# Last attention row's normalising and quantising moved from feed-forward slots 1 to 9 to slots 44 to 52, with the activation table loaded at entry

## Chip, cores and metric

One Trainium2 chip, all 8 NeuronCores, the same program on each; every core works on its own two of the 16 sequences. The metric is the device time of the slowest core in microseconds (us). In what follows PE is the tensor engine (PEld its weight loads), DVE the vector engine, ACT the scalar engine, POOL GpSimd and SP the queue that issues most DMAs.

## What is computed

One transformer layer: attention (softmax over the query axis), a residual and layer norm, then a quantised feed-forward layer with a depthwise convolution and SiLU, again with a residual and layer norm. X is 16 x 2048 x 1024, the hidden width is 4096.

```python
def bit_linear(x, w):        # act_quant: per token 127/max|x|; weight_quant: to -1, 0, 1
    xq = x + stop_gradient(act_quant(x) - x)
    wq = w + stop_gradient(weight_quant(w) - w)
    return einsum('bsd,hd->bsh', xq, wq)

x = layernorm(x + attention(x, Wq, bq, Wk, bk, Wv, bv))
h = bit_linear(x, w1)
h = depthwise_conv1d(h, conv_w, conv_b)      # 3 taps along the sequence
h = silu(h)
x = layernorm(x + bit_linear(h, w2))
```

## The kernel before

Each core has 4096 tokens, 32 rows of 128 (NR = 32, 16 rows a sequence). The kernel has two stages, each written as five programs, one an engine, that meet at semaphores; the order on each engine is the order in its program.

**Attention** goes through the rows with a counter I from 0 to 32. When row g has its attention values, `residual_stats(g)` (DVE) adds the residual into the tile XS and takes its statistics, `row_scalars(g)` (POOL) makes mean and scale, `norm_row(g)` (ACT, L1121) normalises XS in place, and `quantise_row(g)` (DVE) finds the row's largest magnitude (L816), clips it (L819), takes the reciprocal (L824) and writes the int8 tile XQ8 (L828); `xq_to_bf16(g)` (ACT, L1129) turns it into bf16. POOL stores the normalised row (`store_xln`, L1305) and the quantised one (`store_xq`, L1310) to DRAM. XS and XQ have two buffers each, by the row's parity. The maxima of 16 rows at a time are turned round by a matmul with the identity (`turn_maxima`, L488), copied by ACT (`maxima_out`, L1135) and stored (`store_maxima`). All rows but the last, row 31, are finished inside the attention loop; row 31 is finished inside the first slots of the next stage.

**Feed-forward** has chunks of 512 tokens (NC = 8 chunks, c) and 32 groups of hidden columns a chunk (s), together NS = 256 groups. The loop is over slots n, the same on all engines. Slot n has

- PE: `w1_group(n)`, 8 matmuls (L613), which waits for the dequantised group n-3 (`hs_done`), and from slot 43 on `w2_step` (L672), 8 matmuls for step k = n-43. Tile t of a chunk takes 8 steps, so tile 0 ends in slot 50.
- DVE: `dequant(n)` (L916), the running maximum and minimum of group n-2 (`maxmin`, L944 and L946), `right_tap(n-1)` (L925), and from slot 41 on `quantise` (L1000) of step n-41. From slot 51 on, in 4 slots of 8, half a tile's residual (L1014) or its statistics (L1023).
- ACT: `centre_tap(n)` (L1182), `left_scale(n)` (L1190), `silu(n-1)` (L1202) and from slot 41 on `to_bf16` (L1211) of step n-41, which frees PE's step two slots later.
- POOL: `edge(n)` (L1337), `carry(n-1)` (L1343) and `left_add(n-1)` (L1351).

The chain of one group is matmul, L916, L1182 and L1190, L1351, L925, L1202, L944 and L946, across PE, DVE, ACT, POOL, DVE, ACT and DVE. A group's statistics are complete 32 slots on; slots 35 to 40 make the scales of chunk 0 (`scales_at`, on PE, DVE and ACT).

Row 31 and the rest of what is left over stand in these slots:

```python
            if n == 2:                       # DVE
                quantise_row(NR - 1)
            if n == 1:                       # ACT; n == 4: xq_to_bf16, n == 7: maxima_out(1, B[0])
                norm_row(NR - 1)
            if n == 6:                       # PE
                turn_maxima(1, B[0])
```

POOL stores the normalised row in slot 2, the maxima in slot 8 and the quantised row in slot 9. On SP the residual tiles F_xt0 to F_xt3 of the first four tiles are loaded (`load_residual`, L390) after all of row 31 is stored, since F_xt0 lies where XS0 was, F_xt1 where XS1 was, and F_xt3 where XQ0 and XQ1 were. `load_tokens(c)` (L381, L383) loads a chunk's tokens, transposed, and its maxima.

## Time and profile before

| | |
|---|---|
| median of 3 runs | 1511.26 us (1510.2 to 1511.67) |
| time of the profiled execution | 1514.22 us |
| its span, slowest core (4) | 1512.7 us |
| spans of the other cores | 1499.4 to 1510.4 us |
| mean granted clock, core 4 | 0.978 of full speed |
| busy on core 4 | PE 1427.1 (94%), DVE 1160.7 (77%), ACT 956.0 (63%), POOL 654.2 us (43%) |

The profile is of one execution, on its slowest core. Times in it count from the core's first instruction. The attention stage ends at about 553 us, the first feed-forward matmul starts at 560.37 us. A busy PE is not PE at its peak: its clock is granted at one of two levels, 1.2 and 2.4 GHz, and the share granted is shown for a stretch. An instruction's row gives its start, its duration, and in square brackets the idle time before it with what ended it. Two rows of one engine may overlap a little, since an engine takes up the next instruction before the last has drained.

### The profile page before, as it was taken

What the parts mean: (1) busy time and instruction counts of PE and PEld (TensorE: products, weight loads), DVE (VectorE), ACT (ScalarE), POOL (GpSimd) and SP (SyncE); (2) the same over time, 40 slices, a digit from 0 to 9 for tenths busy, and PEclk for the clock granted to TensorE, in tenths of its full rate; (3) what the DMA queues carried; (4) which work ended last, traced back from release to release, by engine and by line L of the source; (5) the groups of instructions that cost most, each with busy time, mean ns of one, the idle gap of its engine ahead of it and who ended that gap; (6) DMA issues with size and microseconds to landing.
All of it is one profiled execution on the core that took longest, in us unless ns stands there. A gap on an engine that the chain in (4) does not pass through costs nothing.

```text
span 1512.7 us, 28953 instructions; the slowest of 8 cores (1499.4 to 1512.7 us)
## 1 busy us (share of the span) xinstructions
PE 1427.1 (94%) x7226; PEld 658.2 (44%) x7226; DVE 1160.7 (77%) x2088; ACT 956.0 (63%) x1427; POOL 654.2 (43%) x1068
## 2 busy tenths in 40 slices
PE   6899999999999977779999999999999999999996
PEld 2444444444444533224444444444444444444444
DVE  1047766738877857889898898898899899898853
ACT  0125544426776537877777777777777777777642
POOL 7001112101112227876665665565656566545311
PEclk9899999999999889999999999999999999999998
DMA  9976888847777782010021021021031030010111
GB/s 130 162 201 208 240 264 252 269 135 236 241 269 256 258 225 84 1 36 1 29 63 57 29 74 47 29 78 43 29 80 41 29 92 29 29 57 29 56 70 43
DMA packets 83669, 170.29 MB, mean 113 GB/s; under 512 B 39040, under 2 KB 41376, under 8 KB 83504
## 3 DMA queue, kind: packets, MB, share of 16 engines
q1 hardware_dynamic: 67056, 128.57, 27.2%
q0 software_dynamic: 16448, 39.87, 11.1%
q8 instruction: 60, 0.98, 0.3%
q14 instruction: 105, 0.86, 0.2%
HBM read 132.72 MB, written 41.96 MB: 115 GB/s over the span
## 4 chain that ended last, share of the span: by engine, by line
PE 75%; DMA 7%; DVE 7%; issue 5%; ACT 3%; POOL 1%; DVEq 1%; SPq 0%; ACTq 0%; POOLq 0%
PE scores L672 27%; PE bank L613 25%; PE scores L476 6%; PE bank L452 5%; PE bank L501 5%; PE bank L440 4%; DMA STA<-w1t 3%; DMA STA<-w2t 2%; DVE F_y L925 2%; ACT F_g L1202 2%; DMA WqB<-wq 1%; DVE misc L816 1%; DMA s_xln<-XS 1%; DMA F_xq<-s_xq 1%; DVE V L724 1%
## 5 line engine op out<-in xcount | busy, mean ns | idle before, releaser
L613 PE MATMUL bank<-F_xq,W1q 128*128 128x512 bf16 (+1 forms) x2048 | 489.2, 383 | 26.5 <-DVE F_hs L916 18.9
L672 PE MATMUL scores<-W2q,F_g 128*128 128x512 fp8e4 x1984 | 463.8, 379 | 4.7 <-ACT F_g L1211 4.7
L1351 POOL TENSOR_TENSOR F_y<-F_y,F_z 128x512 f32<-128x512 f32 (+1 forms) x256 | 349.0, 1363 | 252.0 <-ACT F_z L1190 251.8
L613 PEld LDWEIGHTS bank<-F_xq,W1q 128*128 128x128 fp8e4 x2048 | 199.8, 99 | 281.6 <-issue 54.0
L672 PEld LDWEIGHTS scores<-W2q,F_g 128*128 128x128 bf16 x1984 | 193.7, 98 | 240.4 <-issue 8.1
L1182 ACT ACTIVATE F_y<-F_hs,cols 128x512 f32<-128x512 f32 x256 | 184.4, 720 | 157.0 <-DVE F_hs L916 140.3
L916 DVE TENSOR_TENSOR F_hs<-bank,F_m 128x512 f32<-128x512 f32 (+1 forms) x256 | 175.1, 684 | 67.4 <-PE bank L613 56.8
L1202 ACT ACTIVATE F_g<-F_y,cols 128x512 bf16<-128x512 f32 x256 | 183.9, 719 | 36.6 <-DVE F_y L925 35.3
L925 DVE SCALAR_TENSOR_TENSOR F_y<-F_hs,cols,F_y 128x512 f32<-128x512 f32 (+1 forms) x256 | 191.4, 747 | 1.8 <-POOL F_y L1351 1.6
L1000 DVE TENSOR_TENSOR F_u<-F_g,F_sbc 128x512 int8<-128x512 bf16 x256 | 190.5, 748 | 2.1 <-ACT F_sbc L1218 2.1
L1211 ACT CAST F_g<-F_u 128x512 bf16<-128x512 int8 x256 | 154.6, 605 | 47.1 <-DVE F_u L1000 46.8
L1190 ACT ACTIVATE F_z<-F_hs,cols 128x512 f32<-128x512 f32 x256 | 180.9, 707 | 0.0
L944 DVE TENSOR_TENSOR F_Mx<-F_Mx,F_g 128x512 bf16<-128x512 bf16 x240 | 115.6, 482 | 19.1 <-ACT F_g L1202 18.9
L476 PE MATMUL scores<-XT,UT 128*128 128x512 bf16 (+3 forms) x640 | 128.6, 354 | 1.0 <-issue 1.0
L440 PE MATMUL bank<-WvT,XT 128*128 128x512 bf16 x512 | 115.7, 379 | 7.4 <-ACT UT L1103 7.3
L452 PE MATMUL bank<-XT,GM 128*128 128x512 bf16 x512 | 118.4, 386 | 1.7 <-DVE keyb L761 1.5
L1103 ACT ACTIVATE UT<-bank,cvec 128x512 bf16<-128x512 f32 x64 | 43.3, 685 | 103.7 <-PE bank L452 103.5
L1291 POOL TENSOR_SCALAR ve<-mv 128x1 f32<-128x1 f32 x32 | 7.6, 236 | 232.2 <-DVE mv L808 232.2
L946 DVE TENSOR_TENSOR F_Mn<-F_Mn,F_g 128x512 bf16<-128x512 bf16 x240 | 104.2, 434 | 0.0
L1343 POOL COPY carries<-F_hs 128x2 f32<-128x2 f32 x224 | 75.0, 335 | 66.6 <-DVE F_hs L916 63.4
L476 PEld LDWEIGHTS scores<-XT,UT 128*128 128x128 bf16 x640 | 60.3, 99 | 62.2 <-issue 6.3
L1337 POOL COPY F_hs<-carries 128x2 f32<-128x2 f32 x256 | 81.1, 317 | 1.1 <-DVE F_y L925 0.9
(135 smaller groups left out, 1387.0 us busy)
## 6 DMA issues: line engine op xcount, KB each, us to landing
STA<-w1t SPq DMA_DIRECT2D x64, 512.0 KB, 6.9
STA<-w2t SPq DMA_DIRECT2D x48, 512.0 KB, 6.6
XS<-x SPq DMA_DIRECT2D x32, 512.0 KB, 4.2
s_xln<-XS POOLq DMA_DIRECT2D x32, 512.0 KB, 6.2
F_xt<-s_xln SPq DMA_DIRECT2D x32, 512.0 KB, 3.4
out<-F_xt SPq DMA_DIRECT2D x31, 512.0 KB, 2.6
XT<-xt POOLq DMA_DIRECT2D x32, 256.0 KB, 16.6
s_xq<-XQ POOLq DMA_DIRECT2D x32, 256.0 KB, 6.2
```

The lines of the kernel that those rows point to most:

```text
L440: mm = pe.matmul(out=B[6 + h][:], lhsT=XT[:, t, e8, :], rhs=WvT[:, e8, h * 512:(h + 1) * 512], start=(e8 == 0), stop=(e8 == ECH - 1))
L452: mm = pe.matmul(out=B[6 + i % 2][:], lhsT=GM[:, e8, f * 128:(f + 1) * 128], rhs=XT[:, 4 * g:4 * g + 4, e8, :], start=(e8 == 0), stop=(e8 ...
L476: mm = pe.matmul(out=B[ci][:, 0:n * 128], lhsT=UT[g // 4 % 2][:, f, t % 4 * 128: (t % 4 + 1) * 128], rhs=XT[:, a:a + n, f, :], start=(f == ...
L613: mm = pe.matmul(out=B[4 + (n + 2) % 3][:, 0:w], lhsT=W1q[:, e8, s * 128:(s + 1) * 128], rhs=F_xq[c % 2][:, e8, 512 - w:512], start=(e8 == ...
L672: mm = pe.matmul(out=B[2 * (j % 2) + h][:], lhsT=F_g[:, grow(c, cs), t * 128:(t + 1) * 128], rhs=W2q[:, cs, h * 512:(h + 1) * 512], start= ...
L916: dve.tensor_tensor(out=F_hs[n % 3][:, 2:2 + w], in0=B[4 + (n + 2) % 3][:, 0:w], in1=F_m1[c % 2][:, 0:w], op=ALU.mult).then_inc(hs_done, 1)
L925: dve.scalar_tensor_tensor(out=y, in0=F_hs[n % 3][:, 2:2 + z], scalar=w2c[:, s:s + 1], in1=y, op0=ALU.mult, op1=ALU.add).then_inc(tap2_don ...
L1000: dve.tensor_tensor(out=F_u8[q % 3][:], in0=F_g[:, r:r + 4, t0:t0 + 128], in1=F_sbc[c % 2][:, t0:t0 + 128].unsqueeze(1) .to_broadcast([128 ...
L1182: act.activation(out=F_y[n % 3][:], in_=F_hs[n % 3][:, 1:513], func=AF.Identity, scale=w1c[:, s:s + 1]).then_inc(tap1_done, 1)
L1190: act.activation(out=F_z[n % 2][:], in_=F_hs[n % 3][:, 0:512], func=AF.Identity, scale=w0c[:, s:s + 1]).then_inc(z_done, 1)
L1202: act.activation(out=F_g[:, grow(c, s), :], in_=F_y[n % 3][:], func=AF.Silu, bias=cbc[:, s:s + 1], scale=1.0).then_inc(g_done, 1)
L1351: pool.tensor_tensor(out=y, in0=y, in1=F_z[n % 2][:, a:512], op=ALU.add).then_inc(tap0_done, 1)
```

## The change

Row 31's steps move to slots 44 to 52: normalising (ACT) to 44, the first part of the quantising, a new `row_maximum`, (DVE) to 46, its second part, `scale_row`, to 48; the matmul that turns the maxima (PE, now in bank 7 of PSUM instead of bank 0) to 48, their copy (ACT) to 49, the bf16 copy of the row (ACT) to 50; the stores (POOL) to 46, 50 and 52. The residual loads on SP are split: tiles 0 and 2 before the slots, tiles 1 and 3 after the load of chunk 2's tokens. A wait of the first `w2_step` on the copied maxima goes, and PE's `max_transposes` of chunk 1 (slot 67) gets it. ACT runs one Silu on one column into the scratch tile `prod` before its first slot.

```diff
--- before.py
+++ after.py
@@ -249,6 +249,7 @@
     wtern_done = signal("wtern_done"); taps_done = signal("taps_done")
     xq0_in = signal("xq0_in"); m10_in = signal("m10_in"); h0_mm = signal("h0_mm")
     carry_zero = signal("carry_zero"); h0_done = signal("h0_done")
+    silu_ready = signal("silu_ready")
     xq_in = signals("xq_in", 2); m1_in = signals("m1_in", 2)
     w1_mm = signal("w1_mm"); hs_done = signal("hs_done")
     edge_done = signal("edge_done"); carry_done = signal("carry_done")
@@ -408,16 +409,27 @@
 
         load_tokens(0)
         load_tokens(1)
-        sp.wait_ge(wtern_done, 64)
-        sp.wait_ge(xqm_done, NR)
-        for p in range(2):
-            sp.wait_ge(xq_stored[p], 16 * NR // 2)
-            sp.wait_ge(xln_stored[p], 16 * NR // 2)
-        for j in range(NXT):
-            load_residual(j)
+        def early_residuals():
+            sp.wait_ge(wtern_done, 64)
+            sp.wait_ge(xqm_done, NR - 1)
+            sp.wait_ge(xln_stored[0], 16 * NR // 2)
+            load_residual(0)
+            load_residual(2)
+
+        def late_residuals():
+            sp.wait_ge(xqm_done, NR)
+            for p in range(2):
+                sp.wait_ge(xq_stored[p], 16 * NR // 2)
+            sp.wait_ge(xln_stored[1], 16 * NR // 2)
+            load_residual(1)
+            load_residual(3)
+
+        early_residuals()
         for c in range(NC + 2):
             if 1 <= c < NC - 1:
                 load_tokens(c + 1)
+            if c == 1:
+                late_residuals()
             for j in range(max(0, 4 * c - 6), min(NTILE, 4 * c - 2)):
                 if j == NTILE - 1:
                     store_last()
@@ -620,6 +632,8 @@
             pe.wait_ge(A_done, c + 1)
             if c:
                 pe.wait_ge(sbc_done, c)
+            if c == 1:
+                pe.wait_ge(m1t_done, 2)
             for j in range(4):
                 mm = pe.transpose(out=X7[:, j * 128:(j + 1) * 128],
                                   in_=F_A[:, j * 128:(j + 1) * 128],
@@ -662,8 +676,6 @@
             if kk == 0:
                 if j >= 2:
                     pe.wait_ge(res_done, 2 * (j - 1))
-                else:
-                    pe.wait_ge(m1t_done, 2)
             if j == NTILE - 1:
                 last_columns(c, t, kk)
                 return
@@ -680,8 +692,9 @@
         for n in range(NSLOT):
             if n < NS:
                 w1_group(n)
-            if n == 6:
-                turn_maxima(1, B[0])
+            if n == 48:
+                pe.wait_ge(sbc_done, 1)
+                turn_maxima(1, B[7])
             step = w2_step_of(n)
             if step:
                 w2_step(*step)
@@ -808,7 +821,7 @@
             dve.bn_aggr(out=mv[g % 2][:], in_=bst[:].rearrange("p a b -> p (a b)")
                         ).then_inc(amv_done, 1)
 
-        def quantise_row(g):
+        def row_maximum(g):
             xs = XS[g % 2]
             dve.wait_ge(ln_done, g + 1)
             if g:
@@ -822,6 +835,9 @@
             if g:
                 dve.wait_ge(xqm_done, g)
             dve.reciprocal(out=mc(R1), in_=m1ct[:, g:g + 1]).then_inc(r1_done, 1)
+
+        def scale_row(g):
+            xs = XS[g % 2]
             dve.wait_ge(r1_done, g + 1)
             if g:
                 dve.wait_ge(xqbf_done, g)
@@ -894,7 +910,8 @@
             if I < NT:
                 absum(4 * I + 2)
             if I >= 2:
-                quantise_row(I - 2)
+                row_maximum(I - 2)
+                scale_row(I - 2)
             if NT <= I < NR:
                 ternarise(4 * I)
                 ternarise(4 * I + 1)
@@ -1073,8 +1090,10 @@
             c = scales_at(n, 5)
             if c is not None:
                 token_scales(c)
-            if n == 2:
-                quantise_row(NR - 1)
+            if n == 46:
+                row_maximum(NR - 1)
+            if n == 48:
+                scale_row(NR - 1)
             for h in range(2):
                 j = tile_at(n, h)
                 if j is not None and j < NTILE - 1:
@@ -1224,6 +1243,9 @@
                            scale=F_rs[j % 2][:, 0:1], bias=F_nm[j % 2][:, 0:1]
                            ).then_inc(y_done, 1)
 
+        act.wait_ge(ksum_done, 2)
+        act.activation(out=prod[:, 0:1], in_=cvec[:, 0:1], func=AF.Silu
+                       ).then_inc(silu_ready, 1)
         act.wait_ge(taps_done, 3)
         for n in range(NSLOT):
             if n < NS:
@@ -1234,12 +1256,12 @@
             step = w2_step_of(n + 2)
             if step:
                 to_bf16(*step)
-            if n == 1:
+            if n == 44:
                 norm_row(NR - 1)
-            if n == 4:
+            if n == 49:
+                maxima_out(1, B[7])
+            if n == 50:
                 xq_to_bf16(NR - 1)
-            if n == 7:
-                maxima_out(1, B[0])
             c = scales_at(n, 8)
             if c is not None:
                 copy_scales(c)
@@ -1377,11 +1399,12 @@
             if 1 <= n <= NS:
                 left_add(n - 1)
             if n == 2:
+                store_xq(NR - 2)
+            if n == 46:
                 store_xln(NR - 1)
-                store_xq(NR - 2)
-            if n == 8:
+            if n == 50:
                 store_maxima(1)
-            if n == 9:
+            if n == 52:
                 store_xq(NR - 1)
             j = tile_at(n, 5)
             if j is not None:
```

How it moves instructions, with the numbers of the lines in either file. DVE before, slots 2 and 3 (XS_102 is row 31, XQ_105 its int8 tile):

```order
L916 TENSOR_TENSOR F_hs_119<-bank,F_m_0_153 128x512 [waits w1_mm]
L925 SCALAR_TENSOR_TENSOR F_y_121<-F_hs_118,cols,F_y_121 128x512 [waits tap0_done]
L816 TENSOR_REDUCE misc<-XS_102 128x1 [waits ln_done,m1c_done]
L819 TENSOR_SCALAR m1ct<-misc 128x1 [waits m1_done]
L824 RECIPROCAL misc<-m1ct 128x1 [waits m1c_done,xqm_done]
L828 TENSOR_SCALAR XQ_105<-XS_102,misc 128x1024 [waits r1_done,xqbf_done]
L916 TENSOR_TENSOR F_hs_117<-bank,F_m_0_153 128x512 [waits w1_mm,tap2_done,z_done,carry_done]
```

DVE in the change, from slot 46's `quantise` to slot 49's `dequant`:

```order
L1017 TENSOR_TENSOR F_u_2_132<-F_g,F_sbc_125 128x512 [waits gq_done]
L829 TENSOR_REDUCE misc<-XS_102 128x1 [waits ln_done,m1c_done]
L832 TENSOR_SCALAR m1ct<-misc 128x1 [waits m1_done]
L837 RECIPROCAL misc<-m1ct 128x1 [waits m1c_done,xqm_done]
L933 TENSOR_TENSOR F_hs_119<-bank,F_m_1_154 128x512 [waits w1_mm,tap2_done,z_done,carry_done]
...
L1017 TENSOR_TENSOR F_u_1_131<-F_g,F_sbc_125 128x512 [waits gq_done]
L844 TENSOR_SCALAR XQ_105<-XS_102,misc 128x1024 [waits r1_done,xqbf_done]
L933 TENSOR_TENSOR F_hs_118<-bank,F_m_1_154 128x512 [waits w1_mm,tap2_done,z_done,carry_done]
```

The four instructions have left the place ahead of the fourth `dequant`; three of them now stand between slot 46's `quantise` and slot 47's `dequant`, and the fourth ahead of slot 49's. PE in the change, slot 48:

```order
L625 MATMUL bank<-F_xq_149,W1q 128x512 [waits hs_done]
L625 MATMUL bank<-F_xq_149,W1q 128x512 x7
L500 MATMUL bank<-iden_f,m1ct 16x128 [waits sbc_done,m1c_done]
L684 MATMUL scores<-W2q,F_g 128x512 [waits gq_done]
L684 MATMUL scores<-W2q,F_g 128x512 x7
```

The turning matmul stands between the w1 group and the w2 step of slot 48, and waits for the clipped maximum of slot 46 (`m1c_done`); before, it stood between two w1 groups. ACT in the change, its entry to the feed-forward slots (F_hs_117 is group 0):

```order
L1247 ACTIVATE prod<-cvec 128x1 [waits ksum_done]
L1201 ACTIVATE F_y_120<-F_hs_117,cols 128x512 [waits taps_done,hs_done,edge_done]
L1209 ACTIVATE F_z_123<-F_hs_117,cols 128x512
L1201 ACTIVATE F_y_121<-F_hs_118,cols 128x512 [waits hs_done,edge_done]
L1209 ACTIVATE F_z_127<-F_hs_118,cols 128x512
L1221 ACTIVATE F_g<-F_y_120,cols 128x512 [waits tap2_done,pv_mm]
```

The first row is new; the rest stood so before.

## Rows read from the trace of the kernel before

**Rows 1.** The page: shares of the chain that ended last, by engine.

```profile
PE 75%; DMA 7%; DVE 7%; issue 5%; ACT 3%; POOL 1%; DVEq 1%; SPq 0%; ACTq 0%; POOLq 0%
```

**Rows 2.** Busy us of PE, PEld, DVE, ACT, POOL; clock; DMA; GB/s.

```profile
586.00:640.00 54.00, 40.68 (x174) 15.27 (x173) 43.71 (x86) 43.56 (x65) 45.01 (x66) 1.00 0.12 45
684.00:711.00 27.00, 27.00 (x127) 12.25 (x125) 27.00 (x42) 21.00 (x34) 16.35 (x24) 1.00 0.00 1
```

**Rows 3.** Timeline of DVE, slots 2 to 11: L925 and row 31.

```profile
570.33 0.75 DVE L925 SCALAR_TENSOR_TENSOR F_y<-F_hs,cols,F_y 128x512 f32<-128x512 f32 x1 [1.16 <-POOL F_y L1351]
572.15 1.22 DVE L816 TENSOR_REDUCE misc<-XS 128x1 f32<-128x1024 f32 x1 [1.08 <-ACT XS L1121]
...
574.14 1.80 DVE L828 TENSOR_SCALAR XQ<-XS,misc 128x1024 int8<-128x1024 f32 x1 [0.17 <-DVE misc L824]
...
577.14 0.74 DVE L925 SCALAR_TENSOR_TENSOR F_y<-F_hs,cols,F_y 128x512 f32<-128x512 f32 x1
...
595.99 0.74 DVE L925 SCALAR_TENSOR_TENSOR F_y<-F_hs,cols,F_y 128x512 f32<-128x512 f32 x1
...
598.46 0.75 DVE L925 SCALAR_TENSOR_TENSOR F_y<-F_hs,cols,F_y 128x512 f32<-128x512 f32 x1
```

**Rows 4.** Timeline of ACT, slots 1 to 7: what goes from there.

```profile
568.84 1.28 ACT L1202 ACT_TABLE_LOAD   x1
...
570.76 1.23 ACT L1121 ACTIVATE XS<-XS,nm,rs 128x1024 f32<-128x1024 f32 x1
...
581.50 1.03 ACT L1129 CAST XQ<-XQ 128x1024 bf16<-128x1024 int8 x1
...
589.66 0.24 ACT L1135 COPY m1t<-scores 16x128 f32<-16x128 f32 x1
```

**Rows 5.** Timeline of PE: slot 6, and the w2 steps of 43, 44, 48, 52.

```profile
580.20 0.61 PE L488 MATMUL scores<-iden_f,m1ct 128*16 128x128 f32 x2
...
679.68 1.89 PE L672 MATMUL scores<-W2q,F_g 128*128 128x512 fp8e4 x8 [1.93 <-ACT F_g L1211]
...
683.66 1.89 PE L672 MATMUL scores<-W2q,F_g 128*128 128x512 fp8e4 x8 [0.37 <-ACT F_g L1211]
...
697.47 1.89 PE L672 MATMUL scores<-W2q,F_g 128*128 128x512 fp8e4 x8
...
711.28 1.89 PE L672 MATMUL scores<-W2q,F_g 128*128 128x512 fp8e4 x8
```

**Rows 6.** Timeline of ACT: `to_bf16` in slots 48, 49 and 50.

```profile
702.79 0.62 ACT L1211 CAST F_g<-F_u 128x512 bf16<-128x512 int8 x1 [0.96 <-DVE F_u L1000]
...
705.36 0.60 ACT L1211 CAST F_g<-F_u 128x512 bf16<-128x512 int8 x1
...
709.43 0.62 ACT L1211 CAST F_g<-F_u 128x512 bf16<-128x512 int8 x1 [0.97 <-DVE F_u L1000]
```

**Rows 7.** Timeline of DVE: `quantise` in slots 46 and 47, `dequant` in 56.

```profile
694.31 1.76 DVE L1000 TENSOR_TENSOR F_u<-F_g,F_sbc 128x512 int8<-128x512 bf16 x1
...
697.92 0.68 DVE L1000 TENSOR_TENSOR F_u<-F_g,F_sbc 128x512 int8<-128x512 bf16 x1
...
725.57 0.69 DVE L916 TENSOR_TENSOR F_hs<-bank,F_m 128x512 f32<-128x512 f32 x1 [0.71 <-PE bank L613]
```

**Rows 8.** Timeline of POOL: `left_add` of slot 47.

```profile
694.25 1.27 POOL L1351 TENSOR_TENSOR F_y<-F_y,F_z 128x512 f32<-128x512 f32 x1 [0.49 <-ACT F_z L1190]
```

**Rows 9.** Timeline of PE: the longest idle stretch of slot 35.

```profile
654.36 0.59 PE L624 MATMUL bank<-iden_bf,F_A 128*128 128x128 bf16 x4 [2.61 <-DVE F_A L954]
```

**Rows 10.** As rows 2: the clock after that stretch, and in slot 43.

```profile
654.30:657.00 2.70, 2.64 (x10) 1.29 (x11) 2.70 (x3) 1.01 (x2) 1.54 (x3) 0.50 0.05 14
...
680.00:683.00 3.00, 3.00 (x16) 1.27 (x13) 3.00 (x5) 1.67 (x4) 2.35 (x4) 1.00 0.00 0
```

**Rows 11.** DMA issues of the page: KB each, median us to landing.

```profile
F_xt<-s_xln SPq DMA_DIRECT2D x32, 512.0 KB, 3.4
...
s_xq<-XQ POOLq DMA_DIRECT2D x32, 256.0 KB, 6.2
```

## Prediction

> **What bounds the kernel now.** I read the chain that ended last first, then the busy times by stage, then the timelines of the engines at the two places of the change. The chain lies on PE for 75% of the span [rows 1], but this is an average over two unlike stages of the feed-forward. In slots 6 to 27 (586 to 640 us) no engine is full: of 54.0 us PE is busy 40.7, DVE 43.7, ACT 43.6, POOL 45.0 [rows 2]. What limits there is the loop right_tap, silu, maxmin, right_tap between DVE and ACT; one turn of it is the time from one right_tap to the next, 598.46 - 595.99 = 2.47 us, so I take 2.48 a slot [rows 3]. An instruction put into that loop lengthens it by its full duration. From slot 44 on PE is busy 27.0 of 27.0 us [rows 2], and a slot costs (711.28 - 697.47) / 4 = 3.45 us of 16 matmuls [rows 5]. What only delays DVE or ACT there costs nothing, as long as PE's next operand still comes in time. But DVE is busy 27.0 of 27.0 us too: it has fallen behind in slots 35 to 43, PE's last wait is the 0.37 us before the w2 step of slot 44 [rows 5], and DVE does not sit idle waiting for PE until slot 56 [rows 7]. So the slots that receive row 31 are just those in which DVE has the least to spare. Both halves of the change have to be priced.
>
> **Front: what slots 1 to 9 give back.** From the right_tap in slot 2 to the one in slot 10 pass 595.99 - 570.33 = 25.66 us [rows 3]; eight turns of 2.48 would be 19.84. The excess is 5.8 us, of which 577.14 - 570.33 - 2.48 = 4.3 us lie in one slot. There ACT loads the activation table (1.28) and normalises row 31 (1.23) [rows 4], and then DVE reduces and scales it: 574.14 - 572.15 + 1.80 = 3.8 us, with nothing else between [rows 3]. The rest comes with the bf16 copy (1.03) and the copy of the maxima (0.24) on ACT [rows 4]. All of it goes from there. Their plain sum is 1.28 + 1.23 + 3.8 + 1.03 + 0.24 = 7.6 us, the upper bound of the gain; some ran beside other work, so I take what the slots lost, 5.8 us. The lower bound is the 4.3 of the one slot. What is late next there is the loop itself at 2.48; PE needs 3.45 / 2 = 1.73 for a w1 group at full clock, and has three groups done in advance, so it does not take over.
>
> The table load moves to ACT's entry, where ACT has no work between the last bf16 copy of attention and the first centre_tap: 0, hidden by the load of the first tokens and the first matmuls. If that cover were gone, it would cost 1.28 [rows 4]. The stores on POOL and the split residual loads on SP: 0 here. The early two (tiles 0 and 2) can only be issued behind both token loads of the same queue, so they do not compete with the first one.
>
> **Back: what slots 44 to 52 charge.** I follow the delay from engine to engine against the times of before.
> 1. ACT, slot 44: norm_row, 1.23 [rows 4]. It holds up centre_tap, silu and to_bf16 of slot 45 by about 1.1. DVE's maxmin of slot 46 needs that silu: DVE is 1.0 late.
> 2. DVE, slot 46: reduce, clip and reciprocal before dequant(47). From the reduce to the last piece were 574.14 - 572.15 = 1.99 with the wait before it [rows 3]; the next dequant needs no such wait, so 1.8. DVE is now 2.8 late.
> 3. PE, slot 48: the turning matmul waits for the clipped maximum. Quantise of slot 46 ended at 694.31 + 1.76 = 696.07 [rows 7]; 1.0 later, plus 1.5 for reduce and clip, it is there at 698.5. PE would have started the w2 step at 697.47 [rows 5]. It waits 1.2, and the matmul takes 0.6 [rows 5]: PE is 1.8 late. No buffer hides this matmul, since PE is full; 0.6 is the least that the move can cost.
> 4. Slot 48's quantise and to_bf16 feed the w2 step of slot 50, at 711.28 - 2 x 3.45 = 704.38; the cast ended at 702.79 + 0.62 = 703.41 [rows 5, 6], a margin of 1.0. DVE is 2.8 late, PE 1.8: the margin is just used up. I count 0.2.
> 5. DVE, slot 48: the scaling, issued behind quantise. It took 1.80 at 574.14 [rows 3], where the row of quantise shows both 1.76 beside a left_add and 0.68 without one [rows 7, 8]. I take 0.7, since in my walk the left_add of that slot is over by then, and keep 1.8 for the range. DVE is 3.5 late. Slot 49's margin, (711.28 - 3.45) - (705.36 + 0.60) = 1.9, plus PE's own 2.0, holds. Slot 50's is 711.28 - (709.43 + 0.62) = 1.2 [rows 5, 6]; 1.2 + 2.0 - 3.5 = -0.3. PE is 2.3 late.
> 6. ACT, slots 49 and 50: copies of 0.24 and 1.03 [rows 4]. By slot 51 the margins have grown past 2 us, so 0. Behind it stand only to_bf16 of slot 51 and later; POOL's store waits for it, and with it POOL's next edge, by less than one slot.
>
> The sum of the back is 2.3 us. The least is 0.6 (the matmul alone); the most, all of it in the path, is 1.23 + 1.99 + 1.80 + 1.03 + 0.24 + 0.6 = 6.9 us. I take 2.3, since the two waits that it names come out of the rows' own margins.
>
> On the scaling in point 5 the Trainium skill (GPSIMD Engine Reference, Specifications) says that GpSimd and the vector engine share their SBUF interfaces and contend when DVE's instruction is in a two-port mode or has two SBUF inputs. By the row alone, 0.7, the back is 2.3; by that rule the scaling would meet a left_add in most slots and take 1.8, and the back would be 3.4. The two durations of quantise agree with the rule.
>
> **The late loads.** SP waits for row 31's last store before it loads tiles 1 and 3, and the stores of results stand behind it. Stored in slot 52, some 6.2 us to land, 3.4 us for the load [rows 11]: about 3 slots, so slot 55 to 56. Tile 1 is needed in slot 59, tile 0's result is stored in slot 58. Cost 0; if more than 10 us late, DVE would stand still by the excess.
>
> **Sum.** 5.8 - 2.3 = 3.5 us gained. The profiled execution took 1514.2 us and would take 1510.7. It lies 3 us over the median of the runs, 1511.3; from there 1507.8 us. A difference of 0.2%, or 3.0 us, is about what a measurement of this kernel can tell from no change, so the forecast lies close above that line.
>
> **Rivals.**
> - Hidden. The shift on ACT in slot 44 changes where DVE meets POOL, quantise takes 0.68 in every slot instead of every second, and DVE regains 1.1 in each; only the matmul and some wait remain, 0.8 us. For it: slot 47's quantise took 0.68. Against: slot 46's took 1.76 [rows 7], and long and short take turns from slot 43 to slot 50. Time 1511.3 - 5.0 = 1506.3. Chance 0.2.
> - Exposed. The scaling meets a left_add, the bf16 copy on ACT meets the residual slots 51 and 52, and the back costs 5.3: net 0.5, 1510.8 us. For it: DVE full, and tile 0's residual comes right behind. Chance 0.23.
> - The table is loaded again at the first silu, as it would be if another function took it out in between: 1.3 less gained, 1509.1. Against: in the trace the other functions of the slots run behind the one load of rows 4. Chance 0.03.
> - Slower: the clock falls in slot 48. The idle stretch of 2.61 us before 654.36 was followed by a granted clock of 0.50 (1.2 GHz), while the 1.93 us before the w2 step of slot 43 left 1.00 (2.4 GHz) [rows 5, 9, 10]. If the wait for the clipped maximum comes to over 2.6 us, PE goes on at half clock in a stage that it bounds, and each us of that costs 0.5. With the whole back in the path, 6.9, and 5 us at half clock, 2.5, the kernel would lose 9.4 against 5.8: 1511.3 + 3.6 = 1514.9. Against: my wait is 1.2. Chance 0.04. The Trainium skill (TensorE: Matmul & The Clock Gate, What's actually happening) has the same two levels and an idle array falling to the lower; these rows agree.
>
> **How the numbers follow.** The forecast has 0.5, with its own range of 1506.5 to 1509.5; some seven tenths of it lie beyond the 3.0 us. Faster: 0.36 of the forecast and 0.2 of the hidden case, 0.56. Slower: the clock and the worst of the exposed case, 0.06. Within 0.2%: the rest, 0.38. The range reaches from a gain of 6 us (hidden, with a little more than 5.8 given back) to none: 1505.3 to 1511.0.
>
> **What would show it.** In the changed profile the table load stands before the first centre_tap, and right_taps of slots 2 to 10 lie 2.5 us apart, 19.8 us in all; if they still take over 22, the front is wrong. The w2 step of slot 48 has the turning matmul and a wait of about 1.2 before it, that of slot 50 or 52 one of some tenths; the distance from the w2 step of slot 44 to that of slot 60 grows by 2.3 over 16 x 3.45. A clock of 0.5 there, or an idle DVE before the first residual of tile 1, would make the prediction wrong; so would a back of under 1 or over 4 us in its size.

## The result, and the profile after

The changed kernel took 1505.12 us (median of 6 runs, 1503.15 to 1583.49), the kernel before 1510.73 us beside it on the same chip (median of 6, 1507.72 to 1512.13). The ratio is 0.9957, with a 95% interval of 0.9944 to 0.997: faster, by a few tenths of a per cent, and clear of the noise. In some executions of either kernel the cores of one die run at a lower granted clock and take 20 us and more longer, as in the 1583.49; they count in the medians and not in the ratios. The forecast was a gain of 3.5 us; by the medians it is 5.6 us, and the time lies 0.2 us below the low end of the range. The forecast counted from 1511.3 us, and the kernel before took 0.6 less beside the change, so that much of the distance between 1507.8 and 1505.12 comes from the base.

The profiled execution took 1503.15 us (span 1501.6 us on core 7, the slowest; granted clock 0.982). The chain that ended last in the changed kernel, by engine, has the shape of before [rows 1]:

```profile
PE 75%; DMA 7%; DVE 7%; issue 5%; ACT 3%; POOL 1%; DVEq 1%; SPq 0%; ACTq 0%; POOLq 0%
```

Such shares cannot show a gain of 0.4%. So the stages have to be measured one by one, and on all cores: each core enters the feed-forward at another moment, as attention ends (its first matmul starts between 542 and 579 us in the profiles here), while the whole feed-forward agrees to about 1 us from core to core.

**The front.** DVE of the changed kernel, core 7: the right_taps of slots 2, 10 and 11.

```profile
563.31 0.78 DVE L942 SCALAR_TENSOR_TENSOR F_y<-F_hs,cols,F_y 128x512 f32<-128x512 f32 x1 [0.64 <-POOL F_y L1373]
...
583.48 0.74 DVE L942 SCALAR_TENSOR_TENSOR F_y<-F_hs,cols,F_y 128x512 f32<-128x512 f32 x1
...
585.96 0.75 DVE L942 SCALAR_TENSOR_TENSOR F_y<-F_hs,cols,F_y 128x512 f32<-128x512 f32 x1
```

From slot 2 to slot 10 pass 583.48 - 563.31 = 20.17 us, where it was 25.66 [rows 3], and one turn of the loop is 2.48. The table load that stood in slot 1 [rows 4] now stands ahead of the first centre_tap, and ACT waits 4.56 us behind it for DVE's first result. ACT of the changed kernel, core 7, its entry, and norm_row of slot 44:

```profile
552.41 1.28 ACT L1247 ACT_TABLE_LOAD   x1
553.71 0.20 ACT L1247 ACTIVATE prod<-cvec 128x1 f32<-128x1 f32 x1
558.47 0.72 ACT L1201 ACTIVATE F_y<-F_hs,cols 128x512 f32<-128x512 f32 x1 [4.56 <-DVE F_hs L933]
...
676.87 1.24 ACT L1140 ACTIVATE XS<-XS,nm,rs 128x1024 f32<-128x1024 f32 x1
```

**The back.** PE of the changed kernel, core 7: the w2 step of slot 44; the w1 group, the turning matmul and the w2 step of slot 48; the w2 steps of slots 49, 50, 52 and 60.

```profile
671.36 1.89 PE L684 MATMUL scores<-W2q,F_g 128*128 128x512 fp8e4 x8
...
683.45 1.89 PE L625 MATMUL bank<-F_xq,W1q 128*128 128x512 bf16 x8
685.38 0.38 PE L500 MATMUL bank<-iden_f,m1ct 128*16 128x128 f32 x2
685.69 1.90 PE L684 MATMUL scores<-W2q,F_g 128*128 128x512 fp8e4 x8
...
689.21 1.89 PE L684 MATMUL scores<-W2q,F_g 128*128 128x512 fp8e4 x8
...
693.29 1.89 PE L684 MATMUL scores<-W2q,F_g 128*128 128x512 fp8e4 x8 [0.46 <-ACT F_g L1230]
...
700.19 1.89 PE L684 MATMUL scores<-W2q,F_g 128*128 128x512 fp8e4 x8
...
727.82 1.89 PE L684 MATMUL scores<-W2q,F_g 128*128 128x512 fp8e4 x8
```

Four slots before the turning matmul took 697.47 - 683.66 = 13.81 us [rows 5]; here they take 685.69 - 671.36 = 14.33, so PE is 0.52 late. Slot 50 adds 693.29 - 689.21 - 3.45 = 0.63, with a wait of 0.46 for the cast. From slot 50 to 52 pass 6.90, and from 44 to 60 in all 56.46, against 16 x 3.45 = 55.2: the back costs 1.2 us on this core. The window of slots 44 to 51 on the same core, columns as in rows 2:

```profile
672.00:699.00 27.00, 26.50 (x123) 11.65 (x122) 26.22 (x42) 19.76 (x32) 15.92 (x24) 1.00 0.06 21
```

PE stands still 0.5 of 27.0 us, and the clock is granted in full. DVE, too, is idle for 0.8 us, in the stage in which it had no idle time before [rows 2]. DVE of the changed kernel, core 7, slots 45 to 48:

```profile
678.56 0.68 DVE L1017 TENSOR_TENSOR F_u<-F_g,F_sbc 128x512 int8<-128x512 bf16 x1
...
680.19 0.84 DVE L961 TENSOR_TENSOR F_Mx<-F_Mx,F_g 128x512 bf16<-128x512 bf16 x1 [0.35 <-ACT F_g L1221]
...
681.95 1.89 DVE L1017 TENSOR_TENSOR F_u<-F_g,F_sbc 128x512 int8<-128x512 bf16 x1
683.77 1.21 DVE L829 TENSOR_REDUCE misc<-XS 128x1 f32<-128x1024 f32 x1
...
690.66 1.77 DVE L1017 TENSOR_TENSOR F_u<-F_g,F_sbc 128x512 int8<-128x512 bf16 x1
692.36 0.74 DVE L844 TENSOR_SCALAR XQ<-XS,misc 128x1024 int8<-128x1024 f32 x1
```

**Core 0 differs.** DVE's maxmin and quantise of slot 46 on that core, then PE's w2 step of slot 47, the turning matmul and the w2 step of slot 48:

```profile
677.29 0.84 DVE L961 TENSOR_TENSOR F_Mx<-F_Mx,F_g 128x512 bf16<-128x512 bf16 x1 [0.79 <-ACT F_g L1221]
...
679.05 1.89 DVE L1017 TENSOR_TENSOR F_u<-F_g,F_sbc 128x512 int8<-128x512 bf16 x1
...
677.94 1.89 PE L684 MATMUL scores<-W2q,F_g 128*128 128x512 fp8e4 x8
...
682.48 0.38 PE L500 MATMUL bank<-iden_f,m1ct 128*16 128x128 f32 x2 [0.92 <-DVE m1ct L832]
682.79 1.90 PE L684 MATMUL scores<-W2q,F_g 128*128 128x512 fp8e4 x8
```

Here PE waits 0.92 us for the clipped maximum, the w2 step starts 682.79 - 677.94 - 3.45 = 1.40 late, and the whole back costs 2.1 us. What tells the cores apart lies earlier. PE's clock falls in the slots of the scales, where PE has idle stretches [rows 9, 10], and not at the same moment on every core. Ten us from the right_tap of slot 37 on, cores 0, 7 and 6, and DVE's dequant of slot 40 on core 7:

```profile
649.12:659.12 10.00, 6.84 (x22) 2.68 (x23) 8.97 (x18) 6.67 (x11) 6.45 (x9) 0.83 0.01 2
651.53:661.53 10.00, 6.83 (x17) 2.59 (x18) 8.27 (x17) 5.73 (x10) 6.03 (x9) 0.66 0.00 0
642.71:652.71 10.00, 6.85 (x30) 3.13 (x31) 8.87 (x18) 6.86 (x11) 6.45 (x9) 1.00 0.01 2
...
660.47 0.69 DVE L933 TENSOR_TENSOR F_hs<-bank,F_m 128x512 f32<-128x512 f32 x1 [1.05 <-PE bank L625]
```

The granted clock is 0.83, 0.66 and 1.00. With 0.66 PE spends longer at its lower level, and DVE's dequant waits 1.05 us for it; on core 0 that dequant has no wait. By this clock all cores of the changed kernel fall into three kinds (distances in us; "over" is against 13.81 + 6.90):

| clock over these 10 us | cores, two executions | right_tap of slot 10 to w2 of 44 | w2 44 to 50, over | sum from right_tap of slot 10 to w2 of 60 |
|---|---|---|---|---|
| 0.83 | 0, 4; 1, 2, 4 | 86.4 to 86.5 | 2.1 | 143.8 |
| 0.66 | 1, 2, 3, 5, 7; 3, 5, 6, 7 | 87.8 to 87.9 | 1.2 | 144.3 |
| 1.00 | 6; 0 | 87.5 | 0.4; 1.05 | 143.1; 143.8 |

So the back does not have one price. A core whose PE is late into slot 44 has less left to lose behind it, and the sum over slots 10 to 60 differs much less than its parts. The kernel before has four cores at 0.83 (87.7 us to the w2 step of slot 44) and four at 0.66 (88.3), with a sum of 142.95 and 143.5: over slots 10 to 60 the change costs 0.8 us on both of these kinds. No run set the clock, so that it is what parts the cores is read from these rows and not tested.

**By stage, mean of all cores.** The same distances, read off each core's timelines and averaged over the 8 cores, whatever their kind (us; rt is a right_tap, w2 a w2 step, numbers are slots; the end is the core's span):

| kernel | rt 2 to rt 10 | rt 10 to w2 44 | w2 44 to 48 | 48 to 50 | 50 to 52 | 52 to 60 | first rt to end |
|---|---|---|---|---|---|---|---|
| before | 25.89 | 87.98 | 13.81 | 6.90 | 6.91 | 27.63 | 945.15 |
| changed | 20.14 | 87.46 | 14.53 | 7.51 | 6.91 | 27.62 | 939.97 |
| difference | -5.75 | -0.52 | +0.72 | +0.61 | 0 | 0 | -5.18 |

The forecast's sum was -5.8 + 2.3 = -3.5. The front came as forecast, the back cost 1.3 on the mean, and 0.5 was gained in slots 10 to 44, where the forecast had nothing. The last 0.2 is scattered over the rest.

### The profile page after: what moved, and what is told of

It reads as the page before. It is cut to its first block, busy times and chain, and to the rows that moved or that the text cites. A ratio compares the mean times of both kernels' runs of the same rounds, so it can differ in the third digit from the quotient of the medians.

```text
span 1501.6 us, 28956 instructions; the slowest of 8 cores (1491.1 to 1501.6 us)
## 1 busy us (share of the span) xinstructions
PE 1421.9 (95%) x7226; PEld 656.9 (44%) x7226; DVE 1160.7 (77%) x2088; ACT 958.0 (64%) x1428; POOL 657.2 (44%) x1068
## 4 chain that ended last, share of the span: by engine, by line
PE 75%; DMA 7%; DVE 7%; issue 5%; ACT 3%; POOL 1%; DVEq 1%; SPq 0%; ACTq 0%; POOLq 0%
PE scores L684 27%; PE bank L625 24%; PE scores L488 6%; PE bank L513 5%; PE bank L464 5%; PE bank L452 5%; DMA STA<-w2t 2%; DMA STA<-w1t 2%; DVE F_y L942 2%; ACT F_g L1221 2%; DMA WkB<-wk 1%; DVE misc L829 1%; DMA F_xq<-s_xq 1%; DVE F_u L1017 1%; DMA s_xln<-XS 1%
## 5 line engine op out<-in xcount | busy, mean ns | idle before, releaser
L1359 POOL COPY F_hs<-carries 128x2 f32<-128x2 f32 x256 | 85.1, 333 | 0.2 <-issue 0.2
```

## The experiments

Theory A: the three terms of that table are all there is, and each belongs to one piece of the change. The rival B: the front gave more than it seems, or something outside the feed-forward moved, and the back cost what was forecast. The last column of the table tells them apart; the time of the slowest core is less sharp, since it holds the moment at which that core's attention ends, and several ratios below have wide intervals.

### Both kernels again

No edit. The changed kernel:

> The changed kernel once more, for the size of the effect. Theory (the gain lies in the feed-forward stage alone): from the first right_tap to the end of the span 945.2 us before become 940.0 on every core, and the time falls by 5.2 us, 0.35%. Rival (attention is faster too, 2 to 3 us of the first measurement): the first feed-forward matmul starts earlier than in the kernel before as a mean over the cores, and the time falls by over 7 us.

Measured: 1507.08 us, median of 12 runs, against 1512.62 (35 runs), ratio 0.9946 (0.9909 to 0.9984). By stage: 20.16, 87.28, 14.64, 7.59, 6.90, 27.63; first right_tap to end 939.84. The kernel before:

> The kernel before, unedited, for a second set of eight cores. Theory (the 1.0 us less between the right_taps of slots 34 and 36, seen on all cores of the changed kernel and on none of the kernel before, is a tie between a right_tap on DVE and a left_add on POOL that start within some tens of ns, and falls the same way in each kernel): from the right_tap of slot 10 to the w2 step of slot 44 88.0 us on all cores again, and 945.2 us from the first right_tap to the end. Rival (it falls by chance in each run): some cores near 87.0.

Measured: one execution, 1509.32 us; 25.95, 88.01, 13.81, 6.91, 6.91, 27.62; 945.10, with all eight cores between 944.5 and 945.5, and slots 10 to 44 between 87.7 and 88.4: no core near 87.0. So the means of the stages repeat to 0.2 us from execution to execution, and those of the whole feed-forward to 0.1, which no time of this kernel would show. The means of slots 10 to 44 and of the back also hold how many cores are of which kind, so that 0.5 us there says little by itself; kind against kind says more. (That text's slots 34 and 36 are the right_taps of slots 33 and 35 in the numbering used here: it is the stretch of the tie, below.)

### The table and row 31 apart

The table alone is the kernel before with these lines; the row alone is the changed kernel without them.

```diff
+        act.wait_ge(ksum_done, 2)
+        act.activation(out=prod[:, 0:1], in_=cvec[:, 0:1], func=AF.Silu
+                       ).then_inc(silu_ready, 1)
```

> The kernel before with the one-column Silu at entry as its only edit. Theory (the load stood in the loop of slot 2 with its whole duration): the right_taps of slots 2 to 10 take 1.3 us less, 24.4 instead of 25.7, nothing else moves, time minus 1.3 us. Rival (ACT waited there for something else too): under 0.4 us.

> The changed kernel without the one-column Silu: row 31 moved alone. Theory: 1.3 us more than the changed kernel, in slots 1 to 3, back unchanged; against the kernel before minus 3.9 us. Rival (the load overlaps once row 31 is gone, since silu(0) is not needed until maxmin in slot 3): the two kernels agree within 0.3 us in the feed-forward stage.

Measured: table alone, slots 2 to 10 in 24.53, a gain of 25.89 - 24.53 = 1.36 us, and 944.18 to the end; ratio 0.9997 (0.9985 to 1.0009). Row alone: 21.73, a gain of 4.16, back 14.99 and 7.60, and 941.81 to the end, 3.3 us less than before where 3.9 was expected; ratio 0.9992 (0.9948 to 1.0035). Against the full change the table is worth 21.73 - 20.16 = 1.57 there. Alone, the two parts give 1.36 + 4.16 = 5.52 of the front's 5.75; the table is worth 0.2 more once the row is gone. The table alone reaches the end only 945.15 - 944.18 = 0.97 earlier, not the 1.3 expected: in slots 10 to 44 it took 88.39 against 87.98. Here seven cores of eight have the clock of 0.66 of above (88.6), and one 0.83 (87.2), where the kernel before has four and four; with four and four it would be 87.9, so the 0.4 is the mixture. The row alone has six cores at 0.83 and two at 0.66, and its back costs 2.1 and 1.2 on them, as in the changed kernel; the mean is higher for the same reason. Row 31 is still in the front in the table-alone kernel; its DVE, core 1, slots 2 and 3:

```profile
552.34 0.75 DVE L926 SCALAR_TENSOR_TENSOR F_y<-F_hs,cols,F_y 128x512 f32<-128x512 f32 x1 [0.62 <-POOL F_y L1355]
553.29 1.22 DVE L817 TENSOR_REDUCE misc<-XS 128x1 f32<-128x1024 f32 x1 [0.19 <-ACT XS L1122]
...
558.27 0.74 DVE L926 SCALAR_TENSOR_TENSOR F_y<-F_hs,cols,F_y 128x512 f32<-128x512 f32 x1
```

DVE's wait for the normalised row is 0.19 us, where it was 1.08 [rows 3]: with the table gone from ACT, norm_row is no longer late. What is left is 558.27 - 552.34 = 5.93 us between two right_taps, 3.45 over a turn of the loop.

On the table the Trainium skill (ScalarE: Activation LUTs, What ACT_TABLE_LOAD costs) gives 1283 ns for the load and some 1380 ns of drain with it, 2.66 us a switch. The load's row agrees, 1.28; of a drain nothing shows here, since in the changed kernel the next activation starts 553.71 - 552.41 = 1.30 us after the load does, and hiding the load gave 1.36 and 1.57 us. The measurement decides.

### The back, piece by piece

Row 31's steps cut to one column, all of them, then DVE's alone, then ACT's alone; these kernels leave the rest of that row out, so they measure time and are no replacement. In the first:

```diff
+            nw = 1 if g == NR - 1 else E
-            dve.tensor_reduce(out=mc(M1), in_=xs[:], axis=AX, op=ALU.max,
+            dve.tensor_reduce(out=mc(M1), in_=xs[:, 0:nw], axis=AX, op=ALU.max,
...
-            dve.tensor_scalar(out=XQ8[:], in0=xs[:], scalar1=mc(R1), scalar2=127.0,
+            dve.tensor_scalar(out=XQ8[:, 0:nw], in0=xs[:, 0:nw], scalar1=mc(R1),
...
-            act.activation(out=xs[:], in_=xs[:], func=AF.Identity,
+            act.activation(out=xs[:, 0:nw], in_=xs[:, 0:nw], func=AF.Identity,
...
-            act.copy(out=XQ[g % 2][:], in_=XQ8[:]).then_inc(xqbf_done, 1)
+            act.copy(out=XQ[g % 2][:, 0:nw], in_=XQ8[:, 0:nw]
```

> The changed kernel with row 31's normalising, reduce, scaling and bf16 copy on one column each instead of 1024 (the rest of that row is left out), every wait and the turning matmul kept: what the back costs. Theory (margins hide most of it): against the changed kernel 0.5 to 1.0 us less between the w2 steps of slots 43 and 60, and the wait before slot 48's step goes. Rival (the back costs the 2.3 us that were forecast, and something in front gives more than 5.8): 1.7 us less.

> The changed kernel with DVE's reduce and scaling of row 31 on one column (the rest of that row's maximum and quantised values is left out), normalising and bf16 copy on ACT in full: what ACT's part of the back costs alone. From the w2 step of slot 44 to that of slot 60 pass 55.25 us in the kernel before, 56.57 in the changed one, 55.68 with all four thin. Theory (ACT has idle time in these slots and its 1.23 is absorbed): 55.7, as with all four thin. Rival (the forecast's first step, DVE 1.0 late behind norm_row): 56.2 or more.

> The changed kernel with ACT's normalising and bf16 copy of row 31 on one column (the rest of the row stays unnormalised and uncopied), DVE's reduce and scaling in full: what DVE's part costs alone. Theory (the back is DVE's 1.9 us against margins of 0.7 to 1.0, and the matmul): 56.4 to 56.6 us from the w2 step of slot 44 to that of slot 60, as in the changed kernel. Rival (it takes both together): 56.0 or less.

Measured, w2 44 to 48 and 48 to 50, and what both are over 13.81 and 6.90:

| kernel | 44 to 48 | 48 to 50 | over before |
|---|---|---|---|
| all thin, only the matmul left | 14.23 | 6.92 | 0.43 |
| DVE thin, ACT in full | 14.28 | 7.06 | 0.6 |
| ACT thin, DVE in full | 14.31 | 7.36 | 1.0 |
| changed kernel, its two executions | 14.53, 14.64 | 7.51, 7.59 | 1.3, 1.5 |

The ratio of the all-thin kernel is 0.9983 (0.9935 to 1.0031), which does not tell it from the others; the other two rest on one profiled execution each (1510.87 us for the DVE-thin one, 1508.05 for the ACT-thin one). From slot 44 to 60 they take 55.87 and 56.25 us. The first is nearer to its theory's 55.7 than to the rival's 56.2; the second lies between its theory's 56.4 and its rival's 56.0 and decides neither. These are again means over a mixture, and the kinds read clearer (over before, 44 to 50):

| kernel | on a core at 0.66 | on a core at 0.83 |
|---|---|---|
| all thin | 0.4 | 0.4 |
| DVE thin, ACT in full | 0.4 | 0.6 on two, 1.0 on two |
| ACT thin, DVE in full | 0.8 | 1.3 |
| changed kernel | 1.2 | 2.1 |

So the turning matmul costs 0.4 on every core. On a core at 0.66 row 31 on ACT alone costs nothing and on DVE alone 0.4, and both together 0.8; on a core at 0.83 it is 0.2 to 0.6, 0.8 and 1.7. PE of the all-thin kernel, core 3: turning matmul and w2 step of slot 48, and the w2 step of slot 49.

```profile
677.72 0.39 PE L500 MATMUL bank<-iden_f,m1ct 128*16 128x128 f32 x2
678.05 1.90 PE L684 MATMUL scores<-W2q,F_g 128*128 128x512 fp8e4 x8
...
681.51 1.89 PE L684 MATMUL scores<-W2q,F_g 128*128 128x512 fp8e4 x8
```

Nothing waits here. The w2 step starts 678.05 - 677.72 = 0.33 us after the turning matmul, and the next one 3.46 after that. The row of 0.61 [rows 5] was read where the clock stood at its lower level, as a window around it in the kernel before, core 4, shows:

```profile
579.00:582.00 3.00, 3.00 (x9) 0.72 (x8) 2.54 (x5) 2.14 (x4) 3.00 (x5) 0.50 0.00 0
```

At full clock the matmul displaces 0.3 to 0.4 us.

### A later place: row 31 at slots 52 to 61

The buffers of residual tiles 1 and 2 are exchanged, so that the early loads are tiles 0 and 1, and every step of row 31 goes 8 to 9 slots back.

```diff
+    F_xt[1], F_xt[2] = F_xt[2], F_xt[1]
...
-            if n == 48:
+            if n == 57:
                 pe.wait_ge(sbc_done, 1)
                 turn_maxima(1, B[7])
...
-            if n == 46:
+            if n == 55:
                 row_maximum(NR - 1)
-            if n == 48:
+            if n == 57:
                 scale_row(NR - 1)
...
-            if n == 44:
+            if n == 52:
...
```

> The changed kernel with row 31's steps 8 to 9 slots later (normalising 52, reduce 55, scaling and turning matmul 57, copies 58 and 59, stores 54, 59, 61) and the residual buffers of tiles 1 and 2 exchanged, so that tile 1's load does not wait for row 31. Theory (the back is a matter of DVE's margin, which is 0.7 to 1.2 us in slots 46 to 50 and about 3 in slots 55 to 57): from the w2 step of slot 44 to that of slot 66 the excess over 22 x 3.454 is 0.4, the turning matmul alone, against 1.3 in the changed kernel, so 0.9 us less. Rival (DVE has too little idle time anywhere, and the residual slots 59 to 62 take up the delay): excess 1.3 or more; a wait for tile 2's load would show as idle DVE in slot 67.

Measured: 1506.78 us, ratio 0.9945 (0.9912 to 0.9979). By stage 20.18, 87.16, then 13.81, 6.90, 6.91 with nothing lost, and 28.06 from slot 52 to 60, 0.43 over before; 938.66 us to the end, against 939.97 and 939.84 of the changed kernel. Its PE, core 0, turning matmul and w2 step of slot 57, and the w2 step of 58:

```profile
715.54 0.39 PE L501 MATMUL bank<-iden_f,m1ct 128*16 128x128 f32 x2
715.87 1.90 PE L685 MATMUL scores<-W2q,F_g 128*128 128x512 fp8e4 x8
...
719.33 1.89 PE L685 MATMUL scores<-W2q,F_g 128*128 128x512 fp8e4 x8
```

There, where DVE has waited for PE since slot 56 [rows 7], row 31 costs the matmul and nothing else, on all eight cores. This is the best kernel of the study by the stages, 1.2 us ahead of the change on the mean of the cores (0.8 to 0.9 on those at 0.66, 1.5 to 1.8 on those at 0.83), though its ratio to before does not tell it from that of the change. It also shows that 0.9 of the back's mean of 1.3 us was row 31's work meeting a full DVE.

### The 0.5 us in slots 10 to 44

Before, before again, the table alone and one kernel below need 87.98 to 88.41 us in this stretch, the others 87.02 to 87.94. The kinds of cores make part of this, and slot 33 the rest. DVE and POOL of the kernel before, core 7 (not among the rows shown above): the first instruction of the scales, left_add(33), and right_tap(32):

```profile
651.18 0.69 DVE L954 SCALAR_TENSOR_TENSOR F_A<-F_Mn,F_Mx 128x512 bf16<-128x512 bf16 x1
651.53 1.46 POOL L1351 TENSOR_TENSOR F_y<-F_y,F_z 128x512 f32<-128x512 f32 x1 [0.42 <-ACT F_z L1190]
651.79 1.75 DVE L925 SCALAR_TENSOR_TENSOR F_y<-F_hs,cols,F_y 128x512 f32<-128x512 f32 x1
```

The same three in the changed kernel, core 0:

```profile
638.67 0.69 DVE L971 SCALAR_TENSOR_TENSOR F_A<-F_Mn,F_Mx 128x512 bf16<-128x512 bf16 x1
639.27 0.75 DVE L942 SCALAR_TENSOR_TENSOR F_y<-F_hs,cols,F_y 128x512 f32<-128x512 f32 x1
639.33 1.83 POOL L1373 TENSOR_TENSOR F_y<-F_y,F_z 128x512 f32<-128x512 f32 x1 [0.73 <-ACT F_z L1209]
```

The one that starts second is held, right_tap for 1.0 us and the add for 0.6; and here DVE is in the loop that limits, POOL is not. From this right_tap to the one two slots on pass 5.84 us before and 4.85 after, on all eight cores of both executions of either kernel. It is a tie, for it can fall either way within one kernel: with all of row 31's steps thin, right_tap(32) took 1.84 on cores 0, 1, 2 and 5 and 0.75 on the four others, and with the table line taken out of the change, 1.84 on one core of eight. The four held cores of the former need 940.1 us from the first right_tap to the end (mean), the others 938.9. Two edits turn the tie round: in the kernel before, three copies of one column by POOL ahead of the add of group 33; in the changed kernel, a memset of one column by DVE ahead of right_tap(32).

```diff
+            if n == 33:
+                pool.tensor_copy(out=ve[:], in_=neghalf[:])
+                pool.tensor_copy(out=nm[0][:], in_=neghalf[:])
+                pool.tensor_copy(out=rs[0][:], in_=neghalf[:])
```

```diff
+            if n == 32:
+                dve.memset(wvec[:, 0:1], 0.0)
```

> The kernel before with three one-column copies on POOL between the waits and the addition of left_add(33), slot 34, about 0.4 us. Theory (in slot 33 DVE's right_tap starts 0.26 us after that addition and then lasts 1.75 instead of 0.74, since both use what POOL and DVE share; whoever is first makes the other wait): with the addition 0.4 later right_tap takes 0.75, the addition 1.8, and from the right_tap of slot 10 to the w2 step of slot 44 pass 87.0 instead of 88.0 us. Rival (the 1.0 us comes from something else in the slots of the scales): 88.0 or more.

> The changed kernel with a one-column memset on DVE ahead of right_tap(32), slot 33, some 0.1 us. There right_tap starts 0.03 to 0.06 us before POOL's addition. Theory: POOL is now first, right_tap takes 1.8 instead of 0.75, and the 1.0 us of the slots 33 to 35 is lost again: from the first right_tap to the end 940.9 us instead of 939.9. Rival: 939.9 to 940.1.

Measured: before with the add delayed, 87.12 in place of 87.98 and 88.01 (86.7 for 87.7 on the cores at 0.83, 87.4 for 88.3 on those at 0.66), and 944.26 to the end, so 0.9 us gained by adding work to POOL. The change with right_tap delayed, 88.41 in place of 87.46 and 87.28 (87.6 for 86.5, and 88.9 for 87.9), and 941.31 to the end where 940.9 was expected, some 1.4 more than the changed kernel, 1.0 of it in this stretch. DVE and POOL of the latter, core 0:

```profile
632.83 1.85 DVE L944 SCALAR_TENSOR_TENSOR F_y<-F_hs,cols,F_y 128x512 f32<-128x512 f32 x1
632.86 0.06 DVE L943 MEMSET wvec<- 128x1 f32 x1
632.87 1.27 POOL L1375 TENSOR_TENSOR F_y<-F_y,F_z 128x512 f32<-128x512 f32 x1 [0.73 <-ACT F_z L1211]
```

and of the former, core 0, right_tap(32) with a copy of POOL beside it, and then the add:

```profile
639.21 0.75 DVE L925 SCALAR_TENSOR_TENSOR F_y<-F_hs,cols,F_y 128x512 f32<-128x512 f32 x1
639.28 0.72 POOL L1353 COPY nm<-neghalf 128x1 f32<-128x1 f32 x1
...
640.08 1.27 POOL L1355 TENSOR_TENSOR F_y<-F_y,F_z 128x512 f32<-128x512 f32 x1
```

In the first the memset ends at 632.92, after the add has begun at 632.87, and right_tap takes 1.85 where it took 0.75. In the second the add begins behind right_tap and takes 1.27, its own length, where 1.8 was expected. So the tie is shown from both sides. Why POOL's add begins 0.3 us later in the changed kernel (it was idle 0.73 before it, not 0.42) was not found. The rows narrow it down: in both kernels F_z ends 0.2 us after the start of DVE's first instruction of the scales and right_tap starts 0.6 after it; only the start of the add differs. Before, it lies 0.35 us into that instruction of DVE, in the changed kernel just at its end (638.67 + 0.69 = 639.36).

### All residual loads late

All four residual tiles are loaded behind row 31's last store, not tiles 0 and 2 ahead of the slots.

```diff
-            sp.wait_ge(xln_stored[0], 16 * NR // 2)
-            load_residual(0)
-            load_residual(2)
...
-            load_residual(1)
-            load_residual(3)
+            for j in range(NXT):
+                load_residual(j)
```

> The changed kernel with all four residual loads behind the last store of row 31, as they stood before, instead of two ahead of the slots: what the split is for. Tile 0's residual is due on DVE in slot 51, the store is issued in slot 52 and takes some 6 us, the load 3 to 5. Theory: DVE stands still in slot 51 for about 3 slots, PE runs out of quantised groups two slots later, and the w2 steps of slots 50 to 56 lie some 10 us further apart; its clock falls for a few us behind that; 10 to 14 us more than the changed kernel in all. Rival (the queue has the time): no change.

Measured: 36.18 us from slot 52 to 60 on the mean of the cores in place of 27.62, and 948.68 to the end: 8.7 us lost, more than the whole change gains, and less than the 10 to 14 expected. DVE of this kernel, core 0, its first residual step, then PE's w2 step behind it, and the window of PE's next 5 us:

```profile
710.64 0.75 DVE L1028 SCALAR_TENSOR_TENSOR F_xt<-scores,F_osc,F_xt 128x512 f32<-128x512 f32 x1 [8.16 <-DMA F_xt<-s_xln]
...
714.79 3.57 PE L681 MATMUL scores<-W2q,F_g 128*128 128x512 fp8e4 x8 [6.85 <-ACT F_g L1227]
...
714.70:720.00 5.30, 5.21 (x15) 1.93 (x16) 5.30 (x11) 3.94 (x7) 2.94 (x7) 0.58 0.01 3
```

DVE stands still 8.16 us for the load, PE 6.85, and PE then starts at a granted clock of 0.58: eight matmuls take 3.57 us where they took 1.89. The split of the loads is thus a needed part of the change, and the late half of it (tiles 1 and 3) costs nothing: 27.62 against 27.63 from slot 52 to 60.

## Why the prediction was right or wrong

**Bound and front: right.** 5.8 us was forecast for slots 2 to 10, 5.75 measured; the reading of slots lost in the loop, not the plain sum of 7.6, was the right one. The table load cost nothing at entry.

**Back, step 1: the step that failed.** "DVE is 1.0 late" in slot 46, since norm_row holds up ACT by 1.1. The walk took the margins of one core, core 4, for all. Quantise of slot 46 ended 697.47 - 696.07 = 1.40 us before the w2 step of slot 48 was due [rows 5, 7]. In the changed kernel it ended on core 0 at 679.05 + 1.89 = 680.94, and PE was due at 677.94 + 3.45 = 681.39: 0.45 ahead, so DVE was 0.95 late and the step held, there and on core 4, and the back cost 2.1 of the 2.3. On core 7 quantise ended at 681.95 + 1.89 = 683.84, and PE, after a w1 group of 3.45 / 2 = 1.73 from 683.45 on, was due at 685.18: 1.34 ahead, DVE 0.06 late. So it was on five cores of eight, and there the back cost 1.2. On these five the turns of long and short quantises stand the other way round: slot 45 had the long one to come. The delay of ACT fell also on POOL's left_add, so that this quantise ran alone in 0.68 and gave back 1.1 us, the mechanism of the "hidden" rival, once. All that the delay left was DVE's idle 0.35 us, where core 0 has 0.79. On core 6 quantise of slot 46 ended 3.45 us ahead, and row 31 cost the matmul alone.

**Step 2: right in size.** On core 7 the three pieces run from 683.77 to dequant(47) at 685.71, 1.9 us against 1.8.

**Step 3: right in mechanism, too large.** The forecast was 1.2 of waiting and 0.6 of matmul, PE 1.8 late. On core 0 PE waited 0.92 and was 1.40 late. On core 7 the matmul began at 685.38, 0.20 after PE was due, and the w2 step 0.31 after it: PE 0.5 late; the wait fell by the 1.0 of step 1. The matmul's 0.6 was mis-sized on every core, by 0.3: it came from a row at a granted clock of 0.50, and a duration on PE is good only for a stretch with the same clock.

**Step 4: right in mechanism, too small.** Slot 50's w2 step waited 0.46 for the cast and PE lost 0.63 there on core 7; over slots 48 to 50 seven cores of eight lost 0.7, where 0.2 was counted.

**Step 5: half right.** The scaling took 0.74, as taken: it began at 692.36, half a us behind the end of that slot's left_add (POOL, from 690.62 for 1.27), so the back of 3.4 worked out for a meeting of the two did not come. The second loss, in slot 52, did not come, since DVE had less to catch up with. Step 6 and the late loads were right at 0. In all 2.1, 1.2 or 0.4 by the kind of core, 1.3 and 1.5 as the means of two executions, for 2.3.

**What was not in the sum: the second step that failed.** Slots 10 to 44 were put at nothing, without a reason given. The tie of slot 33 gave 1.0 us there. Over slots 10 to 60 together the change cost 0.8 us on either of the two common kinds, where 2.3 was forecast, and the tie is 1.0 of that difference of 1.5; nothing in the prediction foresaw it. That the mean gained only 0.5 in slots 10 to 44 comes from the cores at 0.66: they gained 0.4, those at 0.83 gained 1.2. The loss lies in slots 39 to 42, behind the dequant that waits for PE (right_taps 9.6 us apart on core 7, 8.0 on core 0; before, 8.6 to 9.0 and 8.2 to 8.3).

**The rivals.** The time is close to that of "hidden" (1506.3), but that is in part luck, since 1.0 us of it is the tie, and only part of its mechanism was there: one quantise shortened on five cores, not one in each slot, and DVE did hold PE up in slots 48 and 50. "Exposed" is out: the scaling met no left_add, and the copies did not reach the residual slots. The table was loaded once in the feed-forward. The clock stayed at 1.00 through slots 44 to 51 on every core, with waits of PE of 0.5 us on most and 0.9 on cores 0 and 4; what a long wait does to it there is shown by the kernel with all loads late. Rival B is out as well: front 5.8 and back 1.3 are measured, the front on each core and the back as a mean of unlike cores, and the remaining difference between 5.2 us in the stages and 5.6 in the medians is of the size by which the attention's end scatters.

## What to carry to other kernels

Work that must be done once belongs in a stage in which its engine waits for another one, and the first slot in which the timeline shows that wait is the place: the same row cost 1.3 us on the mean where DVE was full and 0.4 nine slots later. When an engine is held up, follow the delay also to the engine whose instructions lengthen its own, here POOL for DVE, as it may shorten an instruction elsewhere; and take a duration on PE only from a stretch with the clock that the new place has. Where the slowest core's time scatters by more than the effect, compare one stage's length core by core, and look at the granted clock of each core before averaging: margins read on one core need not be those of the next.

## What the runs showed of the hardware that was not expected

- An instruction of DVE and one of POOL that start close together: the second of them is held. right_tap takes 0.75 first and 1.75 to 1.85 second; left_add takes 1.27 with nothing ahead of it and 1.83 second. In the kernel before, right_tap ended 653.54 - 652.99 = 0.55 us after the add; in the changed one the add ended 641.16 - 640.02 = 1.14 after right_tap. The add that comes first in the kernel before takes 1.46, since it starts inside DVE's first instruction of the scales, and it too ends 652.99 - 651.87 = 1.12 after that one. Some hundredths of a us in the start move the feed-forward of a core by 1 us, and that close the recorded starts don't name the winner: on core 0 of the kernel with all of row 31 thin, right_tap(32) starts at 637.69, the add at 637.72, and right_tap is the one that takes 1.84. The Trainium skill (SBUF — State Buffer, SBUF: two separate sides) calls the shared port pair an exclusive lock that whoever starts first holds for its whole instruction, the other being blocked. These rows agree in who is held; the held one ends 0.1 to 0.2 us sooner after the other than its own length.
- Cores that run the same program differ in when PE's clock falls in the slots of the scales: over the same 10 us the granted clock was 0.83, 0.66 or 1.00. The slots behind it part by 1.4 us, and the price of the same work in slots 44 to 50 was 2.1, 1.2 or 0.4 us.
- Adding three small copies to POOL made the kernel's feed-forward 0.9 us shorter.
- A matmul pair that takes 0.61 us at 1.2 GHz (granted clock 0.50) displaces 0.3 to 0.4 us of PE at 2.4 GHz (1.00).
- After a wait of 6.85 us PE's granted clock was 0.58 over the next 5.3 us, so the wait cost more than its length.
